# Later and shorter low-part subtractions on VectorE in the prologue of a one-layer vision tower

## The edit

The low parts `x12_lo` and `x0_lo` are each made by three subtractions instead of one. The low parts of the query, key and value weights of side 0 leave their places between the `pick_fine` calls. They are now made one kind at a time: those of the first 128 input features behind the moments of tiles 2, 4 and 6, those of the last 64 behind the normalization of image 0. TensorE's `wq_split` signal comes with the last of the latter.

```diff
+            def thirds(n):
+
+                return [slice(i * n // 3, (i + 1) * n // 3) for i in range(3)]
+
             vec.wait_ge(x12_in, 16)
             nc.vector.tensor_copy(x12_hi[:], x12[:]).then_inc(x12_split, 1)
             vec.wait_ge(x12_split, 1)
-            tt(x12_lo[:], x12[:], x12_hi[:].bitcast(F32), ALU.subtract).then_inc(x12_split, 1)
+            for piece in thirds(X12):
+                x = tt(x12_lo[:, piece], x12[:, piece], x12_hi[:, piece].bitcast(F32), ALU.subtract)
+            x.then_inc(x12_split, 1)
...
-            def split_wq_1(side, kinds):
+            def split_wq_1(side, kinds, signal=True):
 
                 vec.wait_ge(wq_hi_ready, KC)
-                tt(wq_cols(wq[TAIL:P, 1], side, kinds), wq_cols(wq_raw[1][TAIL:P], side, kinds),
-                   wq_cols(wq[TAIL:P, 1].bitcast(F32), side, kinds), ALU.subtract).then_inc(wq_split, 1)
+                x = tt(wq_cols(wq[TAIL:P, 1], side, kinds), wq_cols(wq_raw[1][TAIL:P], side, kinds),
+                       wq_cols(wq[TAIL:P, 1].bitcast(F32), side, kinds), ALU.subtract)
+                if signal:
+                    x.then_inc(wq_split, 1)
...
                 step(nc.vector.tensor_copy(x0_hi, x0_raw))
-                tt(x0_lo, x0_raw, x0_hi.bitcast(F32), ALU.subtract).then_inc(x0_split, 1)
+                for piece in thirds(2 * XC):
+                    x = tt(x0_lo[:, piece], x0_raw[:, piece], x0_hi[:, piece].bitcast(F32), ALU.subtract)
+                x.then_inc(x0_split, 1)
...
             regroup(0)
             pick_fine(0)
             pick_fine(1)
-            split_wq_0(0, slice(0, 3))
             pick_fine(2)
-            split_wq_1(0, slice(0, 3))
             pick_fine(3)
             regroup(1)
             vec.wait_ge(h_in, 1)
...
             for t in range(2, NT, 2):
                 x = nc.vector.bn_aggr(mv[:, t], stats[:, t])
             step(x)
+            for kind in range(3):
+                split_wq_0(0, slice(kind, kind + 1))
             vec.wait_ge(fused, 3)
             bk, place = FUSED_AT[1][0]
             x = nc.vector.bn_stats(stats[:, 1], bank[:, bk, place * D:(place + 1) * D])
...
             vec.wait_ge(h_in, 3)
             normalize(0)
+            for kind in range(3):
+                split_wq_1(0, slice(kind, kind + 1), signal=kind == 2)
             split_wq_1(1, slice(2, 3))
             vec.wait_ge(h_in, 4)
             for t in (5, 7):
```

## The program it belongs to

```python
def reference(x, ...):
    h = _L0_tok_ref(x, ...)                       # patches gathered by index, three levels, fused
    h = h + _L0_attn_ref(_layernorm(h), W_qkv, W_out)
    h = h + _L0_ffn_ref(_layernorm(h), Wr, w1, w3, w2, s1, s3, s2)
    return h

def _level(x, idx, W, b, p, gp):                  # in _L0_tok_ref, for p = 1, 2, 4
    t = x.reshape(Bsz, C, h, p, h, p).transpose(0, 2, 4, 3, 5, 1).reshape(Bsz, h * h, p * p * C)
    t = t[:, idx]
    t = t.reshape(Bsz, h * h // gp, gp * p * p * C)
    return t @ W.T + b

qkv = x @ W_qkv.T                                 # in _L0_attn_ref; 192 -> 3 * 12 heads * 64
```

## Baseline

| what | value |
|---|---|
| median of 3 runs | 376.0 us (375.77 to 376.34) |
| the profiled execution's own time | 377.01 us |
| its span | 374.8 us |
| PE busy | 351.9 us (94% of the span) |
| DVE (VectorE) busy | 240.6 us (64%) |
| ACT (ScalarE) busy | 172.2 us (46%) |
| POOL (GpSimd) busy | 142.0 us (38%) |
| mean granted TensorE clock | 0.999 |
| chain that ended last | PE 78%, DVE 9%, issue 4%, DMA 3%, POOL 3%, ACT 1% |
| the 24 indirect gathers on POOL (L419) | 25.6 us, mean 1065 ns |

### Its profile

One profiled execution on the slowest core, in us unless ns is written; L12 is line 12 of the kernel. 1 busy time (PEld: TensorE's weight loads), 2 busy tenths in 40 slices (PEclk: granted clock), 3 DMA queues, 4 the chain that ended last, 5 costly groups with the idle time before them and its releaser, 6 DMA issues.

```text
span 374.8 us, 7404 instructions
## 1 busy us (share of the span) xinstructions
PE 351.9 (94%) x2575; PEld 300.4 (80%) x2575; DVE 240.6 (64%) x694; ACT 172.2 (46%) x463; POOL 142.0 (38%) x128
## 2 busy tenths in 40 slices
PE   0899899999999999999999999999999999999994
PEld 0567588778777877887687767999999999999984
DVE  1968799865985687567668799523456465474430
ACT  1155467885788588667744611013223322332321
POOL 7776013542662242000130056502553743735314
PEclk9999999999999999999999999999999999999999
DMA  7910900014363000000000012259517539454022
GB/s 199 304 20 9 393 6 3 0 43 128 144 214 144 0 0 0 3 1 2 0 2 1 0 57 84 85 158 366 127 44 251 192 105 292 142 151 90 7 21 27
DMA packets 14717, 35.72 MB, mean 95 GB/s; under 512 B 3488, under 2 KB 10256, under 8 KB 13408
## 3 DMA queue, kind: packets, MB, share of 16 engines
q1 hardware_dynamic: 8800, 24.93, 20.0%
q0 software_dynamic: 5888, 10.43, 11.0%
HBM read 27.63 MB, written 7.75 MB: 94 GB/s over the span
## 4 chain that ended last, share of the span: by engine, by line
PE 78%; DVE 9%; issue 4%; DMA 3%; POOL 3%; ACT 1%; SPq 0%; POOLq 0%; DVEq 0%; ACTq 0%
PE bank L558 8%; PE bank L1104 8%; PE bank L562 6%; PE bank L561 6%; PE bank L559 6%; PE bank L560 6%; PE bank L807 5%; PE bank L779 5%; PE bank L791 5%; PE bank L911 4%; PE bank L1108 3%; PE bank L591 2%; DVE wins L1808 2%; POOL slots_in L506 2%; DMA x<-in_x 2%
## 5 line engine op out<-in xcount | busy, mean ns | idle before, releaser
L1307 ACT ACTIVATE gate<-bank 128x320 f32<-128x320 f32 (+1 forms) x60 | 28.0, 469 | 67.5 <-PE bank L562 67.5
L1711 DVE TENSOR_TENSOR he<-gate,bank 128x320 f32<-128x320 f32 x48 | 23.4, 487 | 48.8 <-PE bank L562 48.8
L523 POOL DMA_INDIRECT out_tokens<-ye,wn x24 | 37.7, 1570 | 27.3 <-DVE ye L1848 9.5
L1225 ACT ACTIVATE prob<-bank,negmax 128x256 f32<-128x256 f32 x96 | 44.5, 473 | 3.7 <-DVE negmax L1570 3.7
L1570 DVE TENSOR_REDUCE negmax<-bank 128x2 f32<-128x512 f32 x48 | 32.8, 686 | 16.0 <-PE bank L779 15.7
L533 POOL TENSOR_SCALAR we<-raw 128x3072 fp32r<-128x3072 f32 x6 | 16.5, 2750 | 49.3 <-PE bank L562 43.1
L1104 PE MATMUL bank<-w2e,he 128*128 128x192 f32 x192 | 33.3, 331 | 0.0
L1578 DVE TENSOR_SCALAR prob<-prob,rinv 128x256 f32<-128x256 f32 x96 | 31.9, 374 | 1.7
L1104 PEld LDWEIGHTS bank<-w2e,he 128*128 128x128 f32 x192 | 31.0, 190 | 0.9
L558 PE MATMUL bank<-xd_hi,we 128*128 128x320 f32 x96 | 30.7, 320 | 0.0
L560 PE MATMUL bank<-xd_lo,we 128*128 128x320 f32 x96 | 29.6, 309 | 0.0
(11 more groups left out here) (277 smaller groups left out, 879.8 us busy)
## 6 DMA issues: line engine op xcount, KB each, us to landing
raw<-in_w SPq DMA_DIRECT2D x8, 1536.0 KB, 6.9
w2e<-in_w SPq DMA_DIRECT2D x6, 576.0 KB, 6.4
slots_in<-empty POOLq DMA_DIRECT2D x4, 645.0 KB, 3.8
xd<-slots_in SPq DMA_DIRECT2D x8, 258.0 KB, 6.5
raw<-in_w POOLq DMA_DIRECT2D x4, 384.0 KB, 3.5
w2e<-in_wqkv SPq DMA_DIRECT2D x1, 1152.0 KB, 7.7
wq_rest<-in_wqkv SPq DMA_DIRECT2D x1, 1152.0 KB, 10.3
w2e<-in_w POOLq DMA_DIRECT2D x2, 576.0 KB, 5.4
```

The lines of the kernel that those rows point to most:

```text
L523: nc.gpsimd.indirect_dma_start(out=out, out_offset=bass.IndirectOffsetOnAxis(ap=wn[0:rows, par, s, 1:2].bitcast(I32), axis=0), in_=ye[0:ro ...
L1225: last = fn(prob[:, at, half], bank[:, at, half * TOK:(half + 1) * TOK], ACT.Exp, bias=negmax[:, at, half:half + 1], accum_out=rowsum[:, a ...
```

## On the chip

About level: a run takes 0.45% more time than it did.

The changed kernel takes 377.92 us (median of 16 runs, 377.0 to 378.65). The kernel before, in 16 runs beside it, takes 376.19 us. The ratio is 1.0045, 95% interval 1.0034 to 1.0057: 1.7 us slower, clear of noise. The profiled execution took 378.06 us with a span of 376.2 us, against 377.01 and 374.8 before.

What follows compares the result with a forecast made beforehand. The prediction took waits almost wholly on TensorE until the fused tokens are ready, with VectorE joining from the normalization at 43 us. It summed 0.3 + 0.4 + 1.67 - 0.15 = 2.2 us slower: 378.0 us, range 377.0 to 378.7.

Steps and rivals of the forecast that it cites:

- Earlier gathers buy nothing: GpSimd's last gather lands one to two us earlier, but TensorE reaches the regrouped rows only after its fillers: no gain.
- The slack: Time between the regroup's end at 36.81 us and TensorE reaching its consumer at 38.28 us, after the fillers: 1.47 us.
- 0.17 us for each further piece: VectorE's cost of cutting a subtraction, from 1.34 us for 1,152 columns and 0.56 for 384.
- the thirds at the head of the chain: The coarse patches' low part in three subtractions on VectorE, where the chain of waits begins: adds 0.3 us.
- the pieces before the moments: Three query, key and value pieces (1.67 us) on VectorE find 1.29 us idle and delay the moments by 0.4.
- the three behind the normalization: Three pieces (1.67 us) on VectorE, only 0.15 us idle, ahead of the turned tokens' low part that TensorE's first projection needs.
- VectorE is packed for the next 20 us, so little is won back: After the pieces behind the normalization VectorE has little idle time, so the summed delay of 2.2 us mostly stays.

## Afterwards

### Why the prediction was right

The prediction was 378.0 us (range 377.0 to 378.7), slower. Measured were 377.92 us against 376.19. The direction, the place and the main cause hold. The size came out right partly by luck: the extra instructions were priced too high, and a fall of TensorE's clock, which adds to the time, was left out.

- **The main cause, shown.** The low parts of the weights of the last 64 input features stand behind the normalization of image 0 in VectorE's stream, ahead of the low part of the turned tokens, for which TensorE's first projection waits. With this part of the change alone the kernel took 377.62 us, 1.47 us more than before; with the whole change but this part 376.47 us, 1.45 us less than the changed kernel and not to be told from the kernel before (ratio 1.0003, 0.9983 to 1.0023). In the trace TensorE gets a new wait of 1.21 us for that low part, and one of 0.48 us for the weights.
- **"Earlier gathers buy nothing": right.** A gather of GpSimd that began inside the subtraction of 1,152 columns took 2.12 us, where one that isn't held takes 0.94. With the subtractions moved away, as forecast, the last gather ended one to two us earlier (33.34 us and not 35.22), and the regroup at 35.15 us instead of 36.81. TensorE turned the regrouped rows only behind three filler products, as before. The slack was put at 1.47 us, from the time at which the chain of waits comes to the turn; by TensorE's own timeline, where the turn begins at 38.12 us, it is 1.31. With the weights in thirds at their old places the last gather ended at 33.68 us, nothing was delayed, and the kernel took 375.82 us, ratio 0.9988 (0.9972 to 1.0003): no gain that can be told from none.
- **"0.17 us for each further piece": wrong by more than half.** That was worked out from the durations of single instructions. Back to back they overlap: three pieces of 384 columns took 1.50 us together, and the one of 1,152 columns took 1.34. That is 0.08 us for a further piece, and 0.07 for the patches' (1.10 us in three, 0.96 in one). So the thirds at the head of the chain cost 0.14 us and not 0.3, the pieces before the moments 0.16 us and not 0.4 (the normalization began 5.30 us after the second half's rows were turned, 5.14 before), and the three behind the normalization 1.41 us and not 1.67 (1.97 us for four pieces less 0.56 for the one that stood there already). With the patches in thirds alone the kernel took 375.54 us (ratio 0.9991, 0.9978 to 1.0004), with the first 128 features late alone 376.03 us (0.9995, 0.9976 to 1.0014): neither has a cost that can be told from none.
- **The sum.** The prediction added 0.3 us at the head, 0.4 before the moments and 1.67 behind the normalization, less 0.15 of idle time there: 2.2 us. With the measured sizes it is 0.14 + 0.16 + 1.41 - 0.15 = 1.56 us instead of 2.2. Of that, all but the 0.14 at the head (1.42 us) should stand in the trace, and does, as 1.45 us between the turn of the second half's rows and the low part of the turned tokens.
- **What the prediction left out: the clock.** The prediction priced the wait of TensorE, but not what the idle time may do to its clock. In the profiled execution of the changed kernel the granted clock fell to 0.50 between 48 and 52 us, 1.1 us behind the wait of 1.21 us, and twelve score products took 1.58 us of the chain instead of 0.98. The stretch from the low part of the turned tokens to the row maximum near 70 us grew from 23.86 to 25.10 us. With filler products in the two waits it was 23.88. Executions at a mean clock of 0.995 or less (9 of 16) had a median of 378.47 us, those at 0.997 or more 377.32. The kernel before fell to 0.992 or less in 3 of 23 executions of one comparison and 5 of 23 of the other. Its 20 executions at 0.997 or more in the first of these had a median of 376.09 us, 1.23 us below the changed kernel's 377.32; this is about what the change costs without a fall. But with the main part of the change alone the executions with the lower mean clock were no slower than the others (377.61 and 377.64 us, 3 each), and with the fillers the median was 377.71 us in 6 runs. How much of the 1.73 us is owed to more frequent falls stays open.
- **"VectorE is packed for the next 20 us, so little is won back": right.** In the kernels whose profile kept the clock the stretch from the low part of the turned tokens to that row maximum took 23.86 to 23.88 us with and without the delay.

### What to carry to other kernels

Work taken from a contended place isn't free where it lands: look up, in the engine's own row, how much idle time stands at the new place (1.29 us took one set of subtractions at no measurable cost, 0.15 us made the other cost 1.4 us). Before a wait is shortened, look whether its consumer is already behind it in program order; here TensorE's other work kept it busy until 1.3 us after the rows were ready. For the cost of cutting an instruction into pieces take the spacing of pieces that run back to back, not the difference of single durations.

### What the runs showed of the hardware that wasn't expected

- A gather that GpSimd issued inside a VectorE subtraction with both inputs in SBUF ended 0.82 or 0.83 us after that subtraction, in all five cases with 1,152 columns in three traces (1.27 to 2.12 us instead of 0.94). One already under way when the subtraction began took its usual 0.94 us.
- A wait of 1.2 us on TensorE was followed by a fall of the granted clock in one profiled execution and not in another with the same wait. The fall also came without it: with the last 64 features put back it stood at 0.50 from 42 to 48 us, and TensorE's longest wait in the 6 us before was 0.57 us. Twelve executions of one kernel can so hold two groups 1.7 us apart (376.19 us for the nine at 0.998 or more, 377.92 for the three at 0.992 or less).
- Early in the kernel the one-hot products of 512 columns are spaced 0.43 us apart and then 0.23 to 0.24, with the granted clock at 1.00 in both stretches. The timeline of TensorE in the kernel before:

```profile
14.73 0.63 PE L591 MATMUL bank<-we,x_lo 128*48 128x512 f32 x1
15.16 0.49 PE L591 MATMUL bank<-we,x_hi 128*48 128x512 f32 x1
15.48 0.40 PE L591 MATMUL bank<-we,x_lo 128*48 128x512 f32 x1
15.72 0.39 PE L591 MATMUL bank<-we,x_hi 128*48 128x512 f32 x1
```

  The change of pace comes at 15.2 us there and at 13.9 us in the kernel after. That alone moves everything behind it by some tenths of a microsecond from one execution to the next: twelve of these products took 3.63 to 4.64 us. A comparison of two traces from time zero would have read this as an effect of the change; intervals between events of the same trace did not.
